# Windowed attention: GpSimd adds the keys' rotary parts, and transposes and copy run one tile later

**Profile.** The page is one execution under the profiler, slowest core; times in us unless marked ns, Lnnn a source line. Parts: engine busy times, 40 slices in busy tenths (PEclk is TensorE's granted clock), DMA queues, the critical chain, the costliest instruction groups (busy, mean ns, idle before and its releaser), DMA issues. The chain is left out here.

```text
span 2442.7 us, 54490 instructions
## 1 busy us (share of the span) xinstructions
PE 2229.4 (91%) x20562; PEld 1027.2 (42%) x20563; DVE 1980.4 (81%) x2331; ACT 1412.8 (58%) x1877; POOL 298.2 (12%) x298
## 2 busy tenths in 40 slices
PE   4979999999799999999999999997996797988799
PEld 1434344444343333333333333333554465865333
DVE  5998879789699999999999999995894434844733
ACT  5342223320399999999999999991222113843522
POOL 5000000000000000000000000000451322644000
PEclk9989999999899999999999999998998898988899
DMA  5010012100520000000000000005311455435101
GB/s 223 1 22 33 9 48 48 46 18 1 119 52 10 11 11 11 11 11 11 10 11 11 11 10 11 4 10 215 140 32 58 155 181 188 148 120 168 27 1 69
DMA packets 90330, 138.99 MB, mean 57 GB/s; under 512 B 35425, under 2 KB 67297, under 8 KB 87649
## 3 DMA queue, kind: packets, MB, share of 16 engines
q1 hardware_dynamic: 80608, 104.07, 13.3%
q0 software_dynamic: 9472, 31.47, 4.3%
HBM read 88.32 MB, written 47.19 MB: 55 GB/s over the span
## 5 line engine op out<-in xcount | busy, mean ns | idle before, releaser
L1201 ACT ACTIVATE prob<-S 128x1024 f32<-128x1024 f32 x1024 | 950.9, 1066 | 59.6 <-PE S L1236 46.2
L1340 DVE TENSOR_TENSOR acc<-acc,prob 128x1024 f32<-128x1024 f32 x800 | 927.5, 1227 | 1.2 <-ACT prob L1201 1.2
L1236 PE MATMUL S<-Qst,Kst 128*32 128x512 f16 x8216 | 541.3, 380 | 21.5 <-ACT prob L1201 18.6
L1262 PE MATMUL PO<-prob,V 128*32 128x512 f32 x4096 | 532.2, 594 | 8.1 <-DVE X L1309 8.1
L1236 PEld LDWEIGHTS S<-Qst,Kst 128*32 128x32 f16 x8216 | 216.3, 97 | 468.7 <-issue 218.8
L435 PE MATMUL PT<-xflat,wreg 128*128 128x512 f16 x1440 | 317.0, 382 | 0.0
L847 DVE SCALAR_TENSOR_TENSOR X<-qpad,wd,X 128x1024 f32<-128x1024 f32 (+2 forms) x192 | 231.8, 1277 | 9.7 <-ACT X L542 9.2
L389 PE MATMUL PT<-xflat,wreg 128*128 128x512 f16 x960 | 218.7, 388 | 15.2 <-DVE wreg L788 8.2
L435 PEld LDWEIGHTS PT<-xflat,wreg 128*128 128x128 f16 x1440 | 140.4, 97 | 179.4 <-issue 8.0
L1262 PEld LDWEIGHTS PO<-prob,V 128*32 128x32 f32 x4096 | 126.5, 110 | 112.0 <-DVE X L1309 12.0
L1177 POOL TENSOR_TENSOR X<-X,rsum 128x512 f32 (+1 forms) x16 | 32.6, 2037 | 987.4 <-DVE rsum L1324 987.4
(11 more groups left out here) (353 smaller groups left out, 2449.0 us busy)
## 6 DMA issues: line engine op xcount, KB each, us to landing
qkv_by_expert<-qkvy SPq DMA_DIRECT2D x40, 384.0 KB, 3.2
Qst<-q_parts SPq DMA_DIRECT2D x68, 128.0 KB, 2.9
Kst<-k_parts SPq DMA_DIRECT2D x32, 256.0 KB, 12.0
wreg<-L_conv_W_dram SPq DMA_DIRECT2D x2, 3200.0 KB, 26.7
qkvw<-qkv_w_dram SPq DMA_DIRECT2D x2, 3072.0 KB, 15.4
attended_by_expert<-zeros SPq DMA_DIRECT2D x5, 1024.0 KB, 32.2
projxs<-attended_by_expert SPq DMA_DIRECT2D x40, 128.0 KB, 2.1
X<-x_dram SPq DMA_DIRECT2D x4, 1024.0 KB, 8.9
```

Source lines behind the costliest of these rows:

```text
L1201: nc.scalar.activation(prob[:, k % PRING, :, :], S[:, k % RING, :, :], ACT.Exp, scale=SPLIT2).then_inc(exp_done, 1)
L1236: last = nc.tensor.matmul(S[r:r + HD, k % RING, hh, :], Kst[:, g * HG + h, m * P + r:m * P + r + HD], Qst[:, g, h, :], start=True, stop=True)
L1262: last = nc.tensor.matmul(PO[h * HD:(h + 1) * HD, :], V[:, m, (g * HG + h) * HD:(g * HG + h + 1) * HD], prob[:, u % PRING, h % 2, :], star ...
L1340: nc.vector.tensor_tensor(dst, a, prob[:, (g * UN + u) % PRING, :, :], ALU.add).then_inc(dve_add, 1)
```

**Starting point.**

- time, median of 3 runs: 2444.99 us (2444.67 to 2446.86)
- the profiled execution's own time: 2444.52 us
- its span: 2442.7 us
- PE busy: 2229.4 us (91%)
- DVE busy: 1980.4 us (81%)
- ACT busy: 1412.8 us (58%)
- POOL busy: 298.2 us (12%)
- mean granted TensorE clock: 0.958 of full speed

**Computes.**

```python
x = x + L0_conv(_gn(x))
x = x + L1_conv(_gn(x))
x = x + L2_conv(_gn(x))      # the third layer, below
x = x + L3_conv(_gn(x))

qkv = _moe_linear(xf, routes, qkv_w, qkv_b)            # 4096 tokens x 768
qw = _window_partition(qkv.reshape(Bs, H, W, 3 * C), 8).reshape(-1, 64, 3 * C)
q, k, v = qw.reshape(B_, N, 3, HEADS, HD).transpose(2, 0, 3, 1, 4)   # 64 windows, 8 heads, 64 tokens, 32 wide
def rotate(v, ang, bshape):
    p = v.reshape(*v.shape[:-1], -1, 2)
    o0 = p[..., 0] * c - p[..., 1] * s
    o1 = p[..., 0] * s + p[..., 1] * c
q, k = _rope2(q), _rope2(k)
attn = softmax(q * SCALE @ k.swapaxes(-2, -1), axis=-1)
out = (attn @ v)
```

**Patch.** GpSimd gets a new stage, `rotate`, ahead of its gather and scatter in each iteration: it adds the halves of `t1` and `t2` that belong to the keys into a new buffer `rot`. TensorE keeps the four matmuls of the queries and turns the other four into two transposes of `rot`. The transposes and ScalarE's copy of `psA` run in the slot after the products instead of in the same slot.

```diff
+        SUM0 = C
+        rot = sb("rot", [P, 2, 2 * C - SUM0], F32)
...
+        rot_ready = sem("w2_rot")
...
+            def rotate(i):
+                b = i % 2
+                if i >= 2:
+                    pool.wait_ge(a_done, i - 1)
+                pool.wait_ge(t1_done, i + 1)
+                pool.wait_ge(t2_done, 2 * (i + 1))
+                nc.gpsimd.tensor_tensor(rot[:, b, :], t1[:, b, SUM0:2 * C], t2[:, b, SUM0:2 * C], ALU.add).then_inc(rot_ready, 1)
+
             for i in range(RING - 1):
                 gather(i)
             for i in range(PAIRS + LAG + LATE):
+                if i < PAIRS:
+                    rotate(i)
                 if RING - 1 <= i + RING - 1 < PAIRS:
                     gather(i + RING - 1)
                 if 0 <= i - LAG - LATE < PAIRS:
...
-                for k, stage in ((4, evacuate), (0, copy_qk), (2, exponent), (0, place_v)):
+                for k, stage in ((4, evacuate), (1, copy_qk), (2, exponent), (0, place_v)):
...
-                for q in range(2 * G):
+                for q in range(SUM0 // P):
                     part = slice(q * P, (q + 1) * P)
                     nc.tensor.matmul(psA[:, part], t1[:, b % 2, part], ident, start=True, stop=False)
                     last = nc.tensor.matmul(psA[:, part], t2[:, b % 2, part], ident, start=False, stop=True)
+                pe.wait_ge(rot_ready, i + 1)
+                for q in range(SUM0 // P, 2 * G):
+                    last = nc.tensor.transpose(psA[:, q * P:(q + 1) * P], rot[:, b % 2, q * P - SUM0:(q + 1) * P - SUM0], ident)
                 last.then_inc(a_done, 1)
...
-                for k, stage in ((6, values), (4, transpose_p), (2, scores), (0, transpose_qk)):
+                for k, stage in ((6, values), (4, transpose_p), (2, scores), (1, transpose_qk)):
```

**Predicted.** TensorE bounds a tile at 3.59 us; after the change GpSimd would bound twenty tiles (+3 us) and VectorE the other twelve (-2 us), about +1 us in sum: 2446 us, no change, range 2437 to 2455.

**Outcome.** The edit saved 0.53% of the run time.

The changed kernel took 2430.72 us (median of 5 runs, 2428.11 to 2433.74) beside 2444.67 us before (5 runs, 2439.94 to 2446.86). The ratio is 0.9947, with a 95% interval from 0.9936 to 0.9959: faster by 14 us, at least by 10. The profiled execution of the changed kernel has a span of 2426.3 us; it was the fastest of the five (2428.11 us).

What follows compares the result with a forecast made beforehand.

Steps and rivals of the forecast that it cites:

- the old bound: Third layer's attention: TensorE, without a gap, sets the pace of 3.59 us a tile before the change.
- GpSimd's sum: Add 0.73, issue 0.30, gather 1.41, issue 0.30, scatter 0.99: 3.73 us a tile, 0.14 us above the old pace.
- VectorE's need: VectorE alone would need 3.40 us a tile in the third layer's attention, its only wait being for the scores.
- the 0.19 us a tile: VectorE's wait for the scores, 3.2 us over 17 tiles; all that VectorE lets through of TensorE's saving.
- GpSimd as the new bound, +3 us: Iterations 7 to 26, with add, gather and scatter: GpSimd needs 3.73 us in each of twenty, +3 us.
- faster case: Moved gather loses its 0.42 us collision; GpSimd needs 3.31, VectorE's 3.40 rules, 6 us go: 2439 us; faster by over 0.2%: 0.31.
- The strongest way to slower: Add collides with VectorE's products, 0.42 us more; GpSimd needs 4.15 us, twenty tiles lose 0.56 each: 2454 us; slower: 0.32.

**Why the prediction was wrong: the old bound was right; GpSimd's sum, VectorE's need and the filling were not.**

The change took 14 us off (2430.72 us against 2444.67, ratio 0.9947, interval 0.9936 to 0.9959), where no change was forecast (2446 us, range 2437 to 2455).

**The cause.** TensorE bounded this stage, and the change shortened its work per tile by making four fp32 matmuls into two transposes. The pace fell from 3.59 to 3.31 us a tile. A kernel with that saving and the later slot but without the add on GpSimd (it leaves the keys' sine parts out of the result) had the same 3.31 us and took 2433.27 us; a kernel with only the later slot kept 3.59 us and took 2443.41 us, both against 2444.31 before. The limit is then VectorE: with its sine products cut by half as well, the kernel without the add fell to 3.04 us a tile and 2427.57 us. In the two profiled executions the stage became 12.3 us shorter, 7.3 us in its steady part and 5 us in filling and draining.

**Right: TensorE as the old bound, VectorE close behind it.** The prediction said that TensorE would save 0.66 us and need 2.9 us, and that VectorE would let little of it through. That is the mechanism, and TensorE's part has the right size: in a tile of the kernel without the add where TensorE ran with hardly a gap, the transposing part lasted 1.31 us instead of 1.98 and the tile 2.91 us.

**Wrong: VectorE's need.** The step that failed here is the 0.19 us a tile that VectorE was said to let through: VectorE's own need was put at 3.59 - 0.19 = 3.40 us, by the idle time shown in front of the maximum. It is 3.31. The idle time counts from the recorded end of the operation before. But operations of VectorE that don't wait start about 0.08 us before that end: in the trace before, a sine product of 0.42 us at 2103.46 was followed by the next at 2103.79. A start-to-start time is the better measure. VectorE before (first four lines) and after (last two):

```profile
2103.46 0.42 DVE L2144 TENSOR_TENSOR t<-qkv,tab 128x256 f32<-128x256 f32 x1
2103.79 0.42 DVE L2145 TENSOR_TENSOR t<-qkv,tab 128x256 f32<-128x256 f32 x1
...
2104.43 0.42 DVE L2168 TENSOR_TENSOR ob<-psO,rs 128x256 f32<-128x256 f32 x1
2105.04 0.69 DVE L2150 TENSOR_REDUCE mx<-psS 128x8 f32<-128x512 f32 x1 [0.18 <-PE psS L2243]
...
2103.59 0.42 DVE L2181 TENSOR_TENSOR ob<-psO,rs 128x256 f32<-128x256 f32 x1
2103.93 0.68 DVE L2163 TENSOR_REDUCE mx<-psS 128x8 f32<-128x512 f32 x1
```

From the normalisation to the maximum it was 0.61 us before and 0.34 after, and that 0.27 is the whole gain of a tile.

**Wrong: GpSimd as the new bound, +3 us.** The prediction said that GpSimd, with the add, would need more than the old pace and slow twenty tiles down. This failed step added the average durations of the trace before: add 0.73, gather 1.41, scatter 0.99 and two issue gaps of 0.30, 3.73 us. Measured after: 0.74 + 0.98 + 1.10, with 0.16 and 0.30 of issue and 0.03 between, 3.31 us. Two terms were too large. The gather's 1.41 us held a stall that depended on where it fell in VectorE's work, and it went to 0.97 us when it moved. And the gap before a DMA that follows an add is 0.16 us, not 0.30. The prediction had the shorter gather as its faster case, at 2439 us, but gave it the smaller weight. Its 3.31 us for GpSimd in that case is the measured sum by luck: the gap came out 0.14 us shorter, and the scatter 0.11 us longer. Its pace was VectorE's 3.40 us, which was too long as well. The shorter gather was not what brought the gain: with the later slot alone it fell to 0.97 us as well and the time stayed. But it kept GpSimd from becoming the bound: with 1.41 us, an estimate from the same sum, GpSimd would have needed 3.74 us.

**Wrong: filling and draining were left out.** The prediction multiplied the gain of a steady tile. While the pipeline fills, TensorE is the busiest engine, and slow. Busy times by stretch of the kernel before (stretch, length, PE, PEld, DVE, ACT, POOL, each with its instructions, granted clock, DMA share, GB/s):

```profile
2042.00:2048.00 6.00, 3.75 (x16) 3.49 (x16) 3.12 (x7) 0.40 (x1) 0.00 (x0) 0.50 1.01 422
2048.00:2052.00 4.00, 3.66 (x23) 3.53 (x24) 0.97 (x3) 1.32 (x5) 0.94 (x1) 0.52 0.45 158
```

The granted clock is 0.50 of full speed, TensorE's 1.2 GHz level, after 15 us without a matmul, so each matmul that goes saves more there: the matmuls of one transposing part start 0.43 us apart at that clock and 0.22 us at the full one. Filling fell from 21.17 to 17.67 us, and draining from 16.11 to 14.60, 5 us together. With the later slot alone filling took 19.98 us and draining stayed at 16.19; with TensorE's saved work on top, and no add, they took 17.61 and 14.92. So most of both is TensorE's saved work. The later slot has a part in the filling: alone it brought 1.2 us of it, and the whole change without it 2.4. The clock did not help: from TensorE's first matmul of the stage it stayed at 0.50 for about 12 us in the changed kernel (2039.9 to about 2052) and for about 8 us before (2043.8 to about 2052).

**The strongest way to slower did not come true, but it is real.** It said that GpSimd's add would collide with VectorE's products. In the changed kernel the add lies beside VectorE's maximum and shift, which read PSUM (add at 2104.26, maximum at 2103.93, shift at 2104.71), and takes 0.74 us. With the add done twice it reached into the products and both engines lost: an add took 1.21 us, 0.47 more (0.42 was forecast), VectorE lost 1.02 us a tile, which the prediction had not counted, and it came to 4.34 us a tile, 2450.71 us against 2444.97.

**The later slot.** The prediction gave it no value. Without it TensorE waited for the add in each tile, the tiles took 3.38 us and the kernel 2434.46 us (ratio 0.9962, interval 0.9948 to 0.9976). Alone it is worth nothing measurable (2443.41 us against 2444.31). Beside the add it takes TensorE's wait out of the tile: 3.31 us instead of 3.38, while the intervals of the two times overlap.

**What to carry to other kernels.**

Take an engine's need per tile from start-to-start times in stretches where it does not wait, and not as the pace less the idle time shown. A duration on GpSimd is no constant: before a mean goes into a sum, look at its shortest value and at what VectorE did when it was long, and ask where the operation will stand after the change. And count the filling and the draining of a short pipeline apart, at the clock that TensorE has there.

**What the runs showed of the hardware.**

GpSimd and VectorE take turns when both read two operands from SBUF, as the kernel with the add done twice shows. With adds and products in overlap, GpSimd's add went from 0.74 to 1.21 us and VectorE's product of 128x512 from 0.68 to 1.18. The numbers come near to whole turns: the product that starts at 2101.69, during the first add, ends at 2102.87, which is 0.63 us after 2102.24, when the first add gives way to the second, and alone it takes 0.68. The Trainium skill, SBUF — State Buffer, section "Who interferes with whom", says that a VectorE instruction with two SBUF inputs contends with a GpSimd instruction that reads SBUF, and that whichever issues first blocks the other fully. The trace agrees in the main: the product, which came second, lost 1.18 - 0.68 = 0.50 us, about what was left of the add when it came (2102.31 - 2101.69 = 0.62 us).

A gather or scatter issued by GpSimd is stretched by the VectorE product that is in progress when it starts, and not by one that starts later. Timeline of the kernel before:

```profile
2102.86 0.68 DVE L2140 TENSOR_TENSOR t<-qkv,tab 128x512 f32<-128x512 f32 x1
2102.94 1.45 POOL L2116 DMA_INDIRECT qkv<-qkv_by_expert,pos  x1 [0.82 <-issue]
```

Starting 0.08 us into a product, the gather took 1.45 us. In the changed kernel it starts at 2105.16, 0.16 us ahead of the product, and takes 0.98, though the whole product runs beside it. The scatter at 2103.13, inside a sine product that began at 2102.94, takes 1.10 us instead of 0.99. Over the gathers and scatters of the attention in all seven traces the length follows what is left of the product at the start: 1.42 to 1.45 us with 0.59 to 0.61 us left, 1.20 to 1.25 with 0.36 to 0.40 left, 1.07 to 1.12 with 0.21 to 0.25 left, and 0.94 to 1.01 with 0.13 us or less. Three gathers that started within 0.05 us of a product's start are exceptions: in the kernel with the later slot alone one started at 2100.54, 0.04 us after a product, and took 0.97 us, and there the product was the longer one, 0.76 us instead of 0.68. What inside the gather waits was not tried.
